# Unit vectors and zero masks: made in the mixing stage instead of the last stage, which loads them in two slots and runs in a new order

**Profile.** How to read it: one execution, slowest core, us unless ns; L and a number is a source line. 1 busy time by engine, 2 the same in 40 slices (tenths; PEclk the granted TensorE clock), 3 DMA queues, 4 the chain that set the end, 5 groups by cost and what they waited for, 6 DMA issues and landing times. The chain is left out here.

```text
span 3280.2 us, 44748 instructions
## 1 busy us (share of the span) xinstructions
PE 3014.8 (92%) x14416; PEld 2483.3 (76%) x14416; DVE 1471.0 (45%) x1694; ACT 1464.3 (45%) x2293; POOL 1374.7 (42%) x1010
## 2 busy tenths in 40 slices
PE   8999999999999999997999999999799999266777
PEld 7888888888888888886888888888587777044555
DVE  1004433002004433003666666666444442799993
ACT  3224636323223636324655665665333332445442
POOL 4444544444444444443331542232631220467661
PEclk9999999999999999998999999999899999578888
DMA  4332333533333333334222332221522211311000
GB/s 151 96 109 93 99 116 116 174 120 106 96 109 96 95 113 118 122 119 145 65 70 59 90 78 61 67 64 32 169 83 92 101 58 45 126 52 58 29 32 7
DMA packets 224812, 297.86 MB, mean 91 GB/s; under 512 B 19152, under 2 KB 121936, under 8 KB 222544
## 3 DMA queue, kind: packets, MB, share of 16 engines
q1 hardware_dynamic: 208144, 260.79, 26.2%
q10 hardware_dynamic: 15552, 35.75, 2.9%
q0 software_dynamic: 1024, 0.07, 0.1%
HBM read 244.11 MB, written 52.43 MB: 90 GB/s over the span
## 5 line engine op out<-in xcount | busy, mean ns | idle before, releaser
L45 POOL TENSOR_TENSOR w_lo<-w_raw,w_hi 128x512 fp32r<-128x512 f32 x548 | 714.4, 1306 | 792.9 <-ACT w_hi L181 792.6
L181 ACT CAST w_hi<-w_raw 128x512 fp32r<-128x512 f32 x548 | 339.5, 623 | 848.5 <-PE enc_mm L40 832.5
L38 PE MATMUL enc_mm<-x_hi,w_hi 128*128 128x512 f32 x1664 | 650.5, 391 | 12.4 <-DVE x_lo L45 11.9
L39 PE MATMUL enc_mm<-x_lo,w_hi 128*128 128x512 f32 x1664 | 648.6, 390 | 0.0
L40 PE MATMUL enc_mm<-x_hi,w_lo 128*128 128x512 f32 x1664 | 648.4, 390 | 0.0
L38 PEld LDWEIGHTS enc_mm<-x_hi,w_hi 128*128 128x128 f32 x1664 | 313.1, 188 | 79.1 <-DVE x_lo L45 11.9
L45 POOL TENSOR_TENSOR s_lo<-s_raw,s_hi 128x512 fp32r<-128x512 f32 x128 | 162.3, 1305 | 488.6 <-ACT s_hi L533 488.6
L40 PEld LDWEIGHTS enc_mm<-x_hi,w_lo 128*128 128x128 f32 x1664 | 313.1, 188 | 65.5
L39 PEld LDWEIGHTS enc_mm<-x_lo,w_hi 128*128 128x128 f32 x1664 | 313.1, 188 | 65.5 <-issue 1.0
L38 PE MATMUL proj_ps<-s_hi,wq_hi 128*128 128x512 f32 x512 | 207.9, 406 | 13.0 <-POOL s_lo L45 12.1
L40 PE MATMUL proj_ps<-s_hi,wq_lo 128*128 128x512 f32 x512 | 201.4, 393 | 0.0
(11 more groups left out here) (214 smaller groups left out, 6277.5 us busy)
## 6 DMA issues: line engine op xcount, KB each, us to landing
w_raw<-w_enc SPq DMA_DIRECT2D x548, 256.0 KB, 2.6
s_raw<-s_both SPq DMA_DIRECT2D x128, 256.0 KB, 3.8
s_both<-s_out ACTq DMA_DIRECT2D x64, 256.0 KB, 2.2
attended<-o_sb SPq DMA_DIRECT2D x128, 128.0 KB, 2.6
o_raw<-attended SPq DMA_DIRECT2D x64, 256.0 KB, 3.3
mixed<-ri_out ACTq DMA_DIRECT2D x32, 512.0 KB, 2.6
states<-mixed SPq DMA_DIRECT2D x8, 2048.0 KB, 7.8
pre_i<-xT SPq DMA_DIRECT2D x8, 1024.0 KB, 10.3
```

The lines of the kernel that those rows point to most:

```text
L38: nc.tensor.matmul(out, w_hi, x_hi, start=start, stop=False, **more)
L39: nc.tensor.matmul(out, w_hi, x_lo, start=False, stop=False, **more)
L45: return engine.tensor_tensor(lo, full, hi.bitcast(F32), ALU.subtract)
L181: nc.scalar.copy(w_hi[:, ch], w_raw[:, ch]).then_inc(w_hi_made, 1)
```

**Starting point.**

| what | value |
|---|---|
| time, median of 3 | 3277.91 us (3274.57 to 3281.2) |
| profiled execution | 3282.04 us, span 3280.2 us |
| TensorE busy (matmul) | 3014.8 us, 92% |
| VectorE busy | 1471.0 us, 45% |
| ScalarE busy | 1464.3 us, 45% |
| GpSimd busy | 1374.7 us, 42% |
| mean granted TensorE clock | 0.961 of full |

**Task.**

```python
R = jnp.einsum('bnd,ned->bne', attn_r, int_Wr) - jnp.einsum('bnd,ned->bne', attn_i, int_Wi)
I = jnp.einsum('bnd,ned->bne', attn_r, int_Wi) + jnp.einsum('bnd,ned->bne', attn_i, int_Wr)
phase = jnp.arctan2(Ii * Rj - Ri * Ij, Ri * Rj + Ii * Ij)
f = jnp.cos(phase) * strength[..., None]
sup_r = jnp.einsum('bijd,bjd->bd', f, R)
sup_i = jnp.einsum('bijd,bjd->bd', f, I)
norm = jnp.sqrt(jnp.sum(sup_r ** 2 + sup_i ** 2, axis=-1, keepdims=True) + 1e-08)
sup_r = sup_r / norm
sup_i = sup_i / norm
mr = sup_r @ meas_Mr.T - sup_i @ meas_Mi.T
mi = sup_r @ meas_Mi.T + sup_i @ meas_Mr.T
amp = jnp.sqrt(mr ** 2 + mi ** 2)
out = jax.nn.gelu(_ln(amp @ post_W.T + post_b, post_g, post_be), approximate=False)
...
h = jnp.maximum(h @ W_top1 + b_top1, 0.0)
h = jnp.maximum(h @ W_top2 + b_top2, 0.0)
y = h @ W_top3
```

**Modification.** In the mixing stage ScalarE squares R and I of a tile, GpSimd adds the squares, ScalarE makes the zero mask and the root, VectorE the reciprocal, and GpSimd multiplies R and I by it. Unit vectors (`units`) and masks (`zero_masks`) are stored to DRAM beside `mixed`. These steps of tile i-1 lie between the ones of tile i in each engine's order. The input `o_raw` has four slots, not eight, and the gathers of `strength` are spread over the steps. The top stage loads unit vectors and masks in two slots, and `mixed` too, and has no squares, roots or reciprocals; the weighted vectors overwrite the unit vectors. Its step s works on tile s (cosines and first weights), s-1 (weighted sum, measurement), s-2 (amplitude, post layer) and s-3 (norm of the layer, head), in a new order on every engine. The head's weights are split in step 0.

```diff
 mixing_stage:
+            def squares_sum(i):
+                wait_unit(pool, i, SQUARED)
+                of = unit[:, i % 2]
+                nc.gpsimd.tensor_tensor(of[:, 0], of[:, 0], of[:, 1], ALU.add).then_inc(unit_steps[i % 2], 1)
+            def unit_vector(i):
+                wait_unit(pool, i, INVERTED)
+                of, by = unit[:, i % 2], ri_out[:, i % 2]
+                nc.gpsimd.tensor_tensor(of[:, 1], by[:, 1], of[:, 0], ALU.mult).then_inc(unit_steps[i % 2], 1)
+                wait_unit(pool, i, UNIT_I)
+                nc.gpsimd.tensor_tensor(of[:, 0], by[:, 0], of[:, 0], ALU.mult).then_inc(unit_steps[i % 2], 1)
...
                 for t in range(T):
+                    i = step * T + t
+                    if t == 0 and i:
+                        squares(i - 1)
                     if step + 1 < STEPS:
                         high_of_out(step + 1, 2 * t)
                         high_of_out(step + 1, 2 * t + 1)
-                    k1_to_sbuf(step * T + t)
-                    store(step * T + t)
+                    if i:
+                        root(i - 1)
+                    if i >= 2:
+                        store_unit(i - 2)
+                    k1_to_sbuf(i)
+                    store(i)
+                    if t + 1 < T or i + 1 == TILES:
+                        squares(i)
...
                         low_of_out(step + 1, 2 * t)
                         low_of_out(step + 1, 2 * t + 1)
+                    if step or t:
+                        reciprocal(step * T + t - 1)
                     combine(step * T + t)
+            reciprocal(TILES - 1)
 top_stage, VectorE:
-            def reciprocal(i, n):
-                dve.wait_ge(abs_made, i * N + n + 1)
-                nc.vector.reciprocal(inv[:, n], inv[:, n]).then_inc(inv_made, 1)
...
+            def step(s, slot, t0, t1, t2, t3):
+                begins = isinstance(s, int) and s == 0
+                if t3:
+                    post_stats(s - 3)
+                if t0:
+                    cosine(s, slot, 0)
+                if t3:
+                    post_norm(s - 3)
+                if t0:
+                    cosine(s, slot, 1)
+                    masks(s, slot, 0)
+                    cosine(s, slot, 2)
+                if begins:
+                    low_of_w(range(PIECES // 2))
+                if t3:
+                    row_low(s - 3, 1)
+                if t1:
+                    sum_two(s - 1, 1 - slot)
+                if t0:
+                    masks(s, slot, 1)
+                if t1:
+                    sum_third(s - 1, 1 - slot)
+                if t2:
+                    norm_inverse(s - 2)
+                if t0:
+                    masks(s, slot, 2)
+                if t1:
+                    sum_fourth(s - 1, 1 - slot)
+                if t2:
+                    amplitude2(s - 2)
+                if t0:
+                    cosine(s, slot, 3)
+                if t3:
+                    row_low(s - 3, 2)
+                if t0:
+                    masks(s, slot, 3)
+                    cosine(s, slot, 4)
+                if t3:
+                    last_layer(s - 3)
+                if t0:
+                    masks(s, slot, 4)
+                if t2:
+                    row_low(s - 2, 0)
+                if t0:
+                    cosine(s, slot, 5)
+                    masks(s, slot, 5)
+                if begins:
                     low_of_w(range(PIECES // 2, PIECES))
+                if t1:
+                    sup_low(s - 1)
 top_stage, TensorE:
+            def step(s, slot, t0, t1, t2, t3):
+                if t3:
+                    top1(s - 3)
+                if t0:
+                    add_weights(s, slot, 0)
+                if t3:
                     row_transposed(s - 3, 2)
+                if t0:
+                    add_weights(s, slot, 1)
+                    add_weights(s, slot, 2)
+                if t3:
                     top2(s - 3)
+                if t2:
                     row_transposed(s - 2, 0)
+                if t1:
+                    sup_transposed(s - 1)
+                if t0:
+                    add_weights(s, slot, 3)
+                if t2:
                     post(s - 2)
+                if t0:
+                    add_weights(s, slot, 4)
+                    add_weights(s, slot, 5)
+                if t1:
+                    measurement(s - 1, 0)
+                if t2:
+                    row_transposed(s - 2, 1)
+                if t1:
+                    measurement(s - 1, 1)
```

More of the change, by code:

```diff
@@ L945, in mixing_stage @@
     COLS = T * P
+    TILES = STEPS * T
+    O_SLOTS = 4
     WO_BANKS, K_BANKS = 3, 5
     PARTS = 2 * DT
+    TINY = 2.0 ** -120
     DIF, SUM, RE = 0, 1, 2
     OF_R, OF_I, OF_SUM = 0, 1, 2
+    SQUARED, SUMMED, MASKED, ROOTED, INVERTED, UNIT_I, UNIT_R = range(1, 8)
+    UNIT_STEPS = UNIT_R
     with ExitStack() as ctx:
@@ L967, in mixing_stage @@
         ri_out = sb("ri_out", [P, 2, 2, D], F32)
+        unit = sb("mix_unit", [P, 2, 2, D], F32)
+        zero = sb("mix_zero", [P, D], BF16)
+        tiny, one = sb("mix_tiny", [P, 1], F32), sb("mix_one", [P, 1], F32)
         wo_ps = ctx.enter_context(nc.psum_tensor("wo_ps", [P, WO_BANKS, COLS], F32))
@@ L978, in mixing_stage @@
             sem("wi_hi_made"), sem("re_lo_made"), sem("dif_lo_made"), sem("sum_lo_made"))
-        o_in = [sem("o_in_r"), sem("o_in_i")]
+        o_in = [sem(f"o_in_{slot}") for slot in range(O_SLOTS)]
         ot_hi_made, ot_lo_made = sem("ot_hi_made"), sem("ot_lo_made")
@@ L992, in _, with load_o @@
         def _(sp):
[L993 to L1000, removed]
+            def load_o(step, part):
+                n, half, ri, et = step // HALF, step % HALF, part // DT, part % DT
+                nth = step * PARTS + part
+                if nth >= O_SLOTS:
+                    sp.wait_ge(ot_lo_made, nth - O_SLOTS + 1)
+                src = o_dram[ri, n, et * P:(et + 1) * P, half * COLS:(half + 1) * COLS]
+                sp.dma_start(o_raw[:, part % O_SLOTS], src).then_inc(o_in[part % O_SLOTS], 16)
             def load_wo(i):
@@ L1017, in _ @@
             sp.dma_start(bo[:], b_o).then_inc(consts_in, 16)
-            load_wo(0)
-            load_o(0)
-            for i in range(1, PARTS):
+            for i in range(PARTS):
                 load_wo(i)
+                load_o(0, i)
             sp.dma_start(idx[:], ids).then_inc(ids_in, 16)
@@ L1025, in _ @@
             for step in range(1, STEPS):
-                load_o(step)
+                for part in range(PARTS):
+                    load_o(step, part)
                 if step % HALF == 1 and step // HALF + 1 < N:
@@ L1058, in _, with weights @@
                          ).then_inc(wo_lo_made, 1)
-            for n in range(N):
-                combine(n, 0)
-                combine(n, 1)
+            def weights(n):
                 low_of_dif(n, 0)
@@ L1071, in _, with gather @@
                 low_of_sum(n, 3)
-                if n == 0:
-                    pool.wait_ge(ids_in, 16)
[L1074 to L1079, removed]
+            def squares_sum(i):
[8 more added lines that the diff above has]
+                nc.gpsimd.tensor_tensor(of[:, 0], by[:, 0], of[:, 0], ALU.mult).then_inc(unit_steps[i % 2], 1)
+            def gather(t, f):
+                pool.indirect_dma_start(
+                    out=strength[:, t, f * N:(f + 1) * N], out_offset=None, in_=tables[f],
+                    in_offset=bass.IndirectOffsetOnAxis(ap=idx[:, t, f:f + 1].bitcast(U32), axis=0),
+                ).then_inc(gathered, 16)
+            combine(0, 0)
+            combine(0, 1)
+            for step in range(STEPS):
+                n, half = step // HALF, step % HALF
+                if half == 0:
+                    weights(n)
+                elif n + 1 < N:
+                    combine(n + 1, 0)
+                    combine(n + 1, 1)
+                if step == 0:
+                    pool.wait_ge(ids_in, 16)
+                else:
+                    squares_sum(step * T - 1)
+                    unit_vector(step * T - 1)
+                for t in range(T):
+                    if t + 1 < T or step + 1 == STEPS:
+                        squares_sum(step * T + t)
+                        unit_vector(step * T + t)
+                    gather(step, t)
             pool.wait_ge(gathered, 16 * BT * N)
@@ L1131, in store, with squares, root, store_unit @@
                 act.dma_start(r_dram[half * T + t, :, n], ri_out[:, i % 2]).then_inc(r_stored[i % 2], 16)
-            act.wait_ge(consts_in, 16)
+            def squares(i):
+                act.wait_ge(ri_made, 2 * i + 2)
+                if i >= 2:
+                    act.wait_ge(u_stored[i % 2], 16 * (i // 2))
+                nc.scalar.activation(unit[:, i % 2], ri_out[:, i % 2], ACT.Square).then_inc(unit_steps[i % 2], 1)
+            def root(i):
+                wait_unit(act, i, SUMMED)
+                q = unit[:, i % 2, 0]
+                if i:
```

(133 more changed lines are left out.)

239 lines of the change are left out of this document (99 added, 140 removed).

**Predicted.** The prediction took VectorE to bound the last stage and TensorE the mixing stage. Its terms, -80 (last stage) + 5 (drain) + 20 (mixing loop) + 10 (mixing stage's end), gave -45 us: 3232 us, range 3188 to 3272.

**Outcome.** Run time went down by 3.0%.

The kernel after takes 3177.64 us (median of 4, 3176.12 to 3178.21), the kernel before in the same comparison 3276.24 us: ratio 0.9697, 95% interval 0.968 to 0.9713. That is 99 us less; the forecast was 3232 us, 45 less. The profiled executions have spans of 3280.2 and 3176.0 us.

The account below looks back on a forecast made before the run.

Parts of the forecast that it names:

- The step that failed: Last stage, steady part: VectorE with 37 us and TensorE with about 39 us of work wait for each other, 43 us per tile.
- -80 us for the last stage up to its last cosines: Last stage up to the last cosine: 330 us in place of some 410 us, minus 80.
- Mixing stage, +20 us: Mixing stage: the new loop of about 9 us per tile adds 2.5 us on each of 8 steps, 20 us.
- GpSimd was to slow the combines: Mixing loop: nearer 10.6 than about 9 us per tile if GpSimd slows the combines, as subtracts went from 0.65 to 1.74 us.
- End of the mixing stage, +10 us: End of the mixing stage: it waits for the last tile's unit vector and its store, 10 us more.
- Drain, +5 us: Drain of the last stage: with three tiles in flight it gets 5 us longer.
- The strongest way to a slower kernel: Mixing loop takes 14 us per tile, about 100 us in all; last stage gives back only 70: 3310 us; slower 0.12.

**Why the prediction was wrong.**

The direction was right and the size was not: 45 us less forecast, 99 measured, and 3177.6 us lies under the range.

**The step that failed: that with 37 us of VectorE work and 39 us of TensorE work per tile both would wait for each other, 43 us per tile.** The period is 35.25 us, and VectorE, busy 98%, waited for nothing in it; TensorE was busy 92%. So both were near their limit, as forecast, but the waits put on top did not come. The term was -80 us for the last stage up to its last cosines; from its first VectorE instruction to the eighth tile's sum the traces have -124 us. Three things were read wrongly:

- *TensorE's 39 us were not its work at full clock.* They were 310 us of busy time over 8 tiles; in the steady part it was 37.8 us per tile at a granted clock of 0.84. In after the granted clock there is 1.00, which is the upper of the two levels, 2.4 GHz, throughout, and a tile takes TensorE 32.5 us (110.76 us in 120, times 35.25). When reciprocals were put back the clock fell to between 0.91 and 0.94. The lower clock of before went with TensorE's waits. The Trainium skill, "TensorE: Matmul & The Clock Gate", Part 1, has it that a throttled clock is the default and that activity releases it; the traces agree, with 0.84 in the steady part of before, where TensorE waited, and 1.00 in that of after.
- *VectorE's busy time of before was not all work that set the period.* The 50 us per tile were 403 us over 8 tiles with some 16 us for the head's weights in them, which come once; in the steady part it was 48.3 us of a period of 51.2, not 50 of 53. With the reciprocals cut to one column and nothing else changed, the kernel before went only from 3280 to 3266 us: VectorE then waited for a chain inside one step, cosines, TensorE 10 us, copies, GpSimd 10 us, sum. Two of the four reciprocals had filled that wait, and without them other VectorE instructions ran longer beside GpSimd. Reading 94% busy as "this engine is the limit, and 13 us off it are 13 us off the period" would have been wrong for the old order.
- *The new order was given almost no worth of its own.* With the weights and the sum of a tile put back into the step of its cosines, all work the same, after took 3227.6 us, 50 more (45 by the two ratios to before).

**The main cause of the 99 us** is therefore the two together: the last stage's VectorE lost 13 us of work per tile, and the chain that would then have held it at 42 us or more was cut by the overlap, in which a tile's weights and sum run one step behind its cosines. With 15 us of such work per tile put back in the new order, the kernel took 3271.1 us, 93.5 more; with the overlap alone undone, 50 more. With the work put back and the overlap undone as well, it depends on where the work stands: 3274.8 us with the reciprocals in VectorE's longest wait, so that the overlap was worth only 4 us, which is no more than such a comparison can tell, and 3331.4 us with them behind it. Less work on GpSimd belongs to the cause as well: in the old order without reciprocals, its cut gave 37 us more (3266 to 3230 us). Against all this stands the mixing side, which by itself made the kernel 21 us slower (3301.2 us).

Some of the gain stays unsplit. Without the 21 us of the mixing side, after would be at about 3157 us, an estimate from 3177.6 and 21; the kernel before with reciprocals and GpSimd's unit vectors cut is at 3230. Of these 73 us the overlap, undone by itself, is worth 50. The rest may lie in squares, masks and roots gone from ScalarE, loads in two slots and the other changes of order, which no run tried one by one.

**Mixing stage, +20 us: the size came out right, in part by luck.** First to last combine took 18.1 us longer. Of these 10.4 us are seven waits of TensorE for VectorE's `at_lo`, all in the projection phase; 3.8 pass between its last matmul and the last combine; and its same 1786 matmuls were busy 3.9 us longer. Forecast were 2.5 us on each of eight steps. The loop takes 9.95 us per tile, in the forecast 9 to 10.6. One reason in it was wrong: GpSimd was to slow the combines, and they stayed at 0.63 and 0.69 us; the splits of `o_raw` did get slower, two of them taking 3.02 us in place of 1.29. What lifts the loop above 9 us is GpSimd's own queue, with a gather (1.0 us) behind two products and ahead of the next sum; the tile without a gather there took 8.99 us.

**End of the mixing stage, +10 us:** 9.1 us by the traces. With the old last stage behind it, it was 13 us.

**Drain, +5 us:** +0.9 us; three tiles in flight cost next to nothing there.

**Not forecast:** the first combine comes 7.8 us sooner, 2.5 of it ahead of the mixing stage. The rest falls where the order of the first loads was changed; this was not tried by itself.

**The strongest way to a slower kernel** needed 14 us per tile in the mixing loop, with waits for stores in it, where 9.95 were measured. A unit store does land 5.3 us after its issue, and the next square starts with its landing (2 to 4 us of ScalarE idle time end there), but most of that passes while ScalarE would wait for the combine anyway.

**What to carry to other kernels.**

An engine at 94% busy shows where to look, not what its work is worth: see whether the work to be taken away stands in a wait of a chain, since there it hides. Taking work off an engine and cutting the chain that it waits for can be worth little one by one and much together. Here the reciprocals were worth 14 us in the old order and over 90 in the new one, and the overlap was worth 50 us without them and 4 with them in the wait. An engine's busy time at a reduced clock is no floor for it once its waits go.

**What the runs showed of the hardware.**

VectorE's busy time stretches beside GpSimd's: the same instructions of a tile took 30.1 us with the overlap undone, where GpSimd's long products ran for the most part in VectorE's wait, and 34.7 us in after. The same addition of 128x1024 floats took 1.21 us in after and 3.01 us (mean of eight) in the kernel before with its reciprocals cut to one column. The Trainium skill, "SBUF — State Buffer", section "Who interferes with whom", says that a VectorE instruction with two SBUF inputs contends with a GpSimd instruction that reads SBUF; that fits here, where both inputs of the addition are in SBUF and the combines, which read one input from PSUM, kept 0.63 to 0.69 us.

In the kernel before the same addition kept 1.22 us at 3075.97 us, with a product of GpSimd starting 0.12 us behind it. That product is the longer one there; the next, for the most part beside VectorE instructions that read PSUM, took 2.37 us:

```profile
3076.09 3.34 POOL L1434 TENSOR_TENSOR unit<-states,inv 128x1024 f32<-128x1024 f32 x1 [1.24 <-DVE sup L1654]
3080.53 2.37 POOL L1434 TENSOR_TENSOR unit<-states,inv 128x1024 f32<-128x1024 f32 x1 [1.10 <-DVE inv L1624]
```

A reciprocal of 128x512 floats took 3.33 to 3.35 us in either stage, five times a combine of the same size (0.69).
